# Eight-stage fp32 model kernel: the split of the seventh and last stages' weights into fp16 halves is done by GpSimd in the first stage, and the seventh stage spreads reciprocals as two fp16 parts

## The chip, the cores and the metric

One core of a Trainium2 chip. The metric is the device time of one launch in microseconds; lower is better.

## The reference, cut to what matters

Four layers over x of shape (4, 512, 256), each an attention against a context and then a feed-forward part. The change touches the weights of two stages: the multi-query attention of the last layer (stage 7 of 8) with its parallel feed-forward part, and the mixture of eight experts behind it (stage 8).

```python
# stage 1: sigmoid attention of layer 0, 16 heads of 16
# stage 7: per batch of 512 tokens; 16 heads of 64, one key and one value head
xn  = layer_norm(layer_norm(x))            # gains and offsets applied
q   = xn @ Wq                              # (512, 1024)
k, v = cn @ Wkv[:, :64], cn @ Wkv[:, 64:]  # cn: the normalised context
p   = softmax(q_h @ k.T * 64 ** -0.5 + mask)      # for each head
att = concat_h(p @ v) @ Wout
ffn = (silu(gate) * up) @ W2               # gate, up from xn @ W1
x   = x + att + ffn
# stage 8: two of eight experts for each token, w1, w3, w2 of every expert
```

## The kernel before, in words

Eight stages run one after another, each with its own tiles and semaphores. A stage ends with a barrier of all engines (`Stage.__exit__`, L44), so that no engine begins the next stage before every engine, and what it waits for itself, is done. Each engine has a queue that it works through in program order. Batches are b = 0 to 3, with 512 tokens in four tiles of 128.

Several stages multiply fp32 values as two fp16 parts: hi is the value cast to fp16, lo is the value minus hi, cast to fp16; a product is hi*hi + hi*lo + lo*hi (`three`, L3267 in the seventh stage). So weights must be split into such parts once.

**The first stage** (`sigmoid_attention_stage`, names l0x_...). Per batch there are 16 steps (four groups of heads by four tiles of keys). In each, TensorE makes scores (L361) and weighs the values (L375), and ScalarE takes the sigmoid from PSUM (L410). Tasks for the next batch (keys, values, tokens, queries) are put beside these steps, and VectorE takes their results out of PSUM. GpSimd casts and subtracts the contexts of three batches (L282, L284), folds them (L520, L521), and then computes the inverse standard deviations as a power (`Norm.pool`, L137): for each of them it waits for VectorE's variance (L124), and VectorE's scaling (L130) waits for it. Four of these are `norm`; three are `weights_norm`, for the token weights that are computed in this stage for the next. `weights.weigh` writes its products into a tile `junk`, which nobody reads. SyncE issues the loads, the last of them early in the stage.

**The seventh stage** (`parallel_attention_stage`, names l3x_...). At its start SyncE loads wq, w1, wout and w2 as fp32 into tiles that are used later for other things. ScalarE casts all four (L3425), VectorE subtracts for wq (L3584) and GpSimd for the others (L3248). Meanwhile VectorE and GpSimd normalise, TensorE turns tokens and context (L155), and makes keys (L3298) and values (L3305). Per batch the projections follow (L3267), and then 64 units of attention (a head by a tile of queries), in groups of four: scores (L3341, L3344), mask and maximum on VectorE (L3566), the exponential on ScalarE (L3470), transposes on TensorE (L3354), copies by ScalarE (L3479) or VectorE (L3577), and the weighing of the values (L3370). VectorE inverts the sums of a group (`invert`, L3541). TensorE spreads these reciprocals over the rows (`spread_inv`, L3383): a reciprocal, broadcast over 64 columns, is the stationary operand and the identity the moving one, both fp32, four matmuls a group. ScalarE copies the result (`keep`, L3458), and VectorE scales the output by it (L3548). GpSimd splits that output (L3238, L3240). Parts of the next batch's norms lie among VectorE's units.

Among its other work in this stage GpSimd also splits the weights of the last stage (`WeightSplit`): 32 chunks of 1088 columns, eight a batch. Each is a load (L3094), a cast (L3108), a subtraction (L3110) and a store into `l3f_parts` in DRAM (L3112), all issued from GpSimd's own queue.

```python
def chunk(self, pool, c):
    ...
    G.tensor_copy(hi, raw).then_inc(self.hi_made, 1)
    pool.wait_ge(self.hi_made, c + 1)
    G.tensor_tensor(lo, raw, hi, ALU.subtract).then_inc(self.lo_made, 1)
```

Of the kernel before, what the change touches and what calls it, by code (L numbers as in the profile page):

```python
# [13 lines left out]
ALU = mybir.AluOpType  # L14
# [3 lines left out]
F16 = mybir.dt.float16  # L18
# [139 lines left out]

def sigmoid_attention_stage(core, keys, weights):
# [36 lines left out]
    with Stage(core, "l0x") as st:  # L196
        norm, weights_norm = Norm(st), Norm(st, "_weights")
        junk = st.sb("junk", [P, B - 1, TT, D])
        raw = {n: st.sb(f"{n}_raw", [P, DC, cols]) for n, cols in (("wk", HG * P), ("wv", D), ("wq", HG * P))}
        wk, wv, wq = (st.sb(n, [P, 2, *raw[n].shape[1:]], F16) for n in ("wk", "wv", "wq"))  # L200
        wo = st.sb("wo", [P, DC, D])
# [33 lines left out]
        def _(sp):  # L235
# [27 lines left out]
            context(3)  # L263

        @block.gpsimd
        def _(pool):
# [147 lines left out]
        def _(dve):  # L414
# [59 lines left out]
            for b, start in ((0, 2 * PAIRS + 9), (1, 3 * PAIRS + 9), (2, 3 * PAIRS + 13)):  # L474
# [3 lines left out]
                             start + 2: lambda b=b: (dve.wait_ge(xa_ready, b + 1), weights.weigh(b, junk[:, b], weighed))}  # L478
# [2595 lines left out]
class WeightSplit:  # L3074

    E, COLS = 8, 4352  # L3080
    CUTS = 4
    M = COLS // CUTS
    PER = E * CUTS // B
    ALL = E * CUTS

    def __init__(self, st):
        self.nc, self.dram = st.nc, st.core.dram
        self.raw, self.parts = st.sb("raw", [P, 2, self.M]), st.sb("raw_parts", [P, 2, 2, self.M], F16)
        self.raw_in = [st.sem(f"raw_in{i}") for i in range(2)]
        self.parts_out = [st.sem(f"parts_out{i}") for i in range(2)]  # L3090
        self.hi_made, self.lo_made = st.sem("split_hi_made"), st.sem("split_lo_made")

    def load(self, pool, c):
        pool.dma_start(self.raw[:, c % 2, :], self.dram["l3f_weights"][c // self.CUTS, :,  # L3094
                                                                       (c % self.CUTS) * self.M:(c % self.CUTS + 1) * self.M]
                       ).then_inc(self.raw_in[c % 2], 16)

    def chunk(self, pool, c):
        G = self.nc.gpsimd
        i = c % 2  # L3100
        if c + 1 < self.ALL:
            self.load(pool, c + 1)
        raw, hi, lo = self.raw[:, i, :], self.parts[:, i, 0, :], self.parts[:, i, 1, :]
        pool.wait_ge(self.raw_in[i], c // 2 * 16 + 16)
        if c >= 2:
            pool.wait_ge(self.parts_out[i], c // 2 * 16)
        pool.nop(nofuse=True)
# [630 lines left out]
```

## Time and profile before

| | |
|---|---|
| time before, median of 3 runs | 1864.82 us (1859.22 to 1869.31) |
| profiled execution, own time | 1864.95 us |
| its span | 1863.1 us |
| TensorE matmul busy | 1561.5 us (84%) |
| VectorE busy | 1029.6 us (55%) |
| ScalarE busy | 846.8 us (45%) |
| GpSimd busy | 531.8 us (29%) |
| mean granted TensorE clock | 0.916 of full speed |

The span runs from the first to the last instruction of the slowest core; the execution's own time is a little longer. Busy time is summed over instructions; for TensorE the ends of matmuls are modelled, so that consecutive ones overlap in the records and a busy TensorE is not one at its peak. In the rows, PE is TensorE's matmul, PEld its weight load, DVE is VectorE, ACT is ScalarE, POOL is GpSimd, SPq is SyncE issuing transfers. A share over the whole span mixes eight stages with different limits.

### The profile page before, as it was taken

Reading aid. Unit: us, or ns where it says so; the run is one execution under the profiler, and the core shown is the slowest. Engines: PE = TensorE matmul, PEld = TensorE weight load, DVE = VectorE, ACT = ScalarE, POOL = GpSimd, SP = SyncE. Lnnn points to the kernel's source line nnn. Section 1 sums busy time; section 2 is a strip of 40 time slices with the busy share of each in tenths; the row PEclk is TensorE's granted clock in tenths of the full one; section 3 lists DMA queues with packets and bytes.
Section 4 is the critical chain, followed back from the end, with each engine's and each line's share of the span. In section 5 each row is a group of like instructions: output and inputs, shape, how many; then the busy total and the mean of one; then the engine's idle time right before and its main releaser. Section 6 shows DMA issues by size and latency. Waiting matters only on the chain. (4 is left out here: it accounts for less than half of the span.)

```text
span 1863.1 us, 30267 instructions
## 1 busy us (share of the span) xinstructions
PE 1561.5 (84%) x10502; PEld 1036.1 (56%) x10502; DVE 1029.6 (55%) x2714; ACT 846.8 (45%) x1757; POOL 531.8 (29%) x573
## 2 busy tenths in 40 slices
PE   5999887783568588957999999999999945999994
PEld 2232476561256356744557466656746724888883
DVE  6444555557782652356773685486366365444443
ACT  2767423133510112315773676377377412555551
POOL 3100110001240073424182065028205415333321
PEclk8999896895899899987999999999999977999997
DMA  3000200201061036853032023003202114777775
GB/s 127 1 1 1 92 12 1 91 1 47 1 224 40 25 106 195 249 190 137 6 140 83 1 94 125 11 25 133 84 1 97 61 54 153 235 237 236 235 227 170
DMA packets 90015, 183.79 MB, mean 99 GB/s; under 512 B 10624, under 2 KB 56576, under 8 KB 89544
## 3 DMA queue, kind: packets, MB, share of 16 engines
q1 hardware_dynamic: 72360, 123.76, 20.5%
q0 software_dynamic: 17536, 58.51, 9.1%
q8 instruction: 67, 1.10, 0.2%
q14 instruction: 52, 0.43, 0.1%
HBM read 143.91 MB, written 44.40 MB: 101 GB/s over the span
## 5 line engine op out<-in xcount | busy, mean ns | idle before, releaser
L3470 ACT ACTIVATE l3x_prob<-l3x_biased,l3x_neg_max 128x512 f32<-128x512 f32 x256 | 183.9, 721 | 38.6 <-DVE l3x_neg_max L3566 35.3
L3566 DVE CUSTOM_DVE_ANT_0 l3x_biased<-ps,l3x_mask 128x512 f32<-128x512 f32 x256 | 173.5, 681 | 14.9 <-PE ps L3344 8.6
L2925 PE MATMUL ps<-l3f_x_hi,l3f_w 128*128 128x256 f16 x1012 | 171.3, 274 | 3.8 <-DVE l3f_x_lo L3052 2.4
L410 ACT ACTIVATE l0x_prob<-ps 128x1024 f32<-128x1024 f32 x128 | 122.4, 1028 | 70.3 <-PE ps L361 70.3
L3354 PE MATMUL ps<-ident,l3x_prob 128*128 128x128 f32 x1024 | 143.3, 284 | 1.4 <-ACT l3x_prob L3470 1.4
L2925 PE MATMUL ps<-l3f_x_lo,l3f_w 128*128 128x256 f16 x506 | 138.7, 274 | 0.0
L3479 ACT ACTIVATE l3x_probT<-ps 128x512 f32<-128x512 f32 x192 | 112.3, 587 | 44.5 <-PE ps L3354 44.2
L3370 PE MATMUL ps<-l3x_probT,l3x_v 128*64 128x256 f32 x1024 | 124.6, 385 | 5.0 <-ACT l3x_probT L3479 5.0
L3354 PEld LDWEIGHTS ps<-ident,l3x_prob 128*128 128x128 f32 x1024 | 112.5, 143 | 28.2 <-issue 22.2
L3041 DVE TENSOR_TENSOR l3f_h<-l3f_silu,ps 128x256 f32<-128x256 f32 x115 | 48.3, 421 | 140.6 <-ACT l3f_silu L2990 140.6
L2925 PEld LDWEIGHTS ps<-l3f_x_hi,l3f_w 128*128 128x128 f16 x1012 | 99.5, 98 | 18.5 <-issue 4.3
L2883 POOL DMA_INDIRECT y_rows<-l3f_y,l3f_y_no x46 | 45.4, 988 | 181.2 <-ACT l3f_y L2999 174.2
L2939 PE MATMUL ps<-l3f_w,l3f_h_hi 128*128 128x256 f16 x552 | 96.2, 274 | 0.0
L3370 PEld LDWEIGHTS ps<-l3x_probT,l3x_v 128*64 128x64 f32 x1024 | 67.8, 136 | 47.3 <-issue 12.0
L3577 DVE COPY l3x_probT<-ps 128x512 f32<-128x512 f32 x64 | 44.2, 691 | 89.6 <-PE ps L3354 88.8
L2990 ACT ACTIVATE l3f_silu<-ps 128x256 f32<-128x256 f32 x138 | 52.7, 382 | 81.8 <-PE ps L2925 80.2
L3341 PE MATMUL ps<-l3x_k_hi,l3x_q 128*128 128x512 f16 x256 | 78.3, 388 | 13.4 <-DVE l3x_neg_max L3566 13.1
L3267 PE MATMUL ps<-l3x_x_hi,l3x_w 128*128 128x512 f16 x256 | 81.9, 381 | 0.0
L3110 POOL TENSOR_TENSOR l3x_raw_parts<-l3x_raw,l3x_raw_parts 128x1088 f16<-128x1088 f32 x32 | 72.2, 2256 | 2.7
L375 PE MATMUL ps<-l0x_prob,l0x_v 128*32 128x512 f32 x512 | 68.0, 604 | 2.9 <-DVE l0x_oT L457 2.5
L3238 POOL CAST l3x_o_hi<-l3x_o 128x256 f16<-128x256 f32 x64 | 27.8, 435 | 132.3 <-DVE l3x_o L3548 132.3
L3444 ACT ACTIVATE l3x_q<-ps 64x512 f16<-64x512 f32 x64 | 37.8, 591 | 61.0 <-PE ps L3267 60.6
(629 smaller groups left out, 3545.5 us busy)
## 6 DMA issues: line engine op xcount, KB each, us to landing
l3f_w<-l3f_parts SPq DMA_DIRECT2D x23, 1408.0 KB
l3f_w<-l3f_parts SPq DMA_DIRECT2D x23, 768.0 KB, 6.4
l3x_raw<-in_l3f_weights POOLq DMA_DIRECT2D x32, 544.0 KB, 3.9
l3f_parts<-l3x_raw_parts POOLq DMA_DIRECT2D x32, 544.0 KB, 3.2
l2f_w<-in_l2f_w SPq DMA_DIRECT2D x46, 256.0 KB, 3.1
xs_rows<-in_blank_rows SPq DMA_DIRECT2D x1, 5934.0 KB, 28.0
l2f_xs<-xs_rows SPq DMA_DIRECT2D x23, 258.0 KB, 3.2
l2f_y_in<-y_rows SPq DMA_DIRECT2D x8, 512.0 KB, 6.9
```

The source lines that it names most:

```text
L375: last = nc.tensor.matmul(ps[r:r + 32, AV_BANK, :], v[:, b % 2, j, g % 2 * 8 + g // 2 * 4 + head, :, :], prob[:, n % KEPT, head, :], start ...
L410: nc.scalar.activation(prob[:, n % KEPT, 2 * h:2 * h + 2, :], ps[:, bank:bank + 2, :], ACT.Sigmoid, scale=0.25).then_inc(prob_ready, 1)
L2925: last = nc.tensor.matmul(ps[:, f % RING, g * N:(g + 1) * N], w13[:, i, part, c * 2 * F + at:c * 2 * F + at + P], x[:, i, c, :], start=(n ...
L2939: last = nc.tensor.matmul(ps[:, 4 + i, j * D:(j + 1) * D], hT[0:m, i, f, j * P:(j + 1) * P], w2[0:m, i, part, f * D:(f + 1) * D], start=(n ...
L3110: G.tensor_tensor(lo, raw, hi, ALU.subtract).then_inc(self.lo_made, 1)
L3267: last = nc.tensor.matmul(out, a, b, start=(begin and n == 0), stop=(end and n == len(passes) - 1))
L3341: nc.tensor.matmul(ps[:, (u + i) % 3, :], q2[:, 2 * hp + i, tile], k_hi[:], start=True, stop=False)
L3354: last = nc.tensor.transpose(ps[:, turned_bank(unit), s * P:(s + 1) * P], prob[:, unit % 4, s * P:(s + 1) * P], core.ident[:])
L3370: last = nc.tensor.matmul(ps[rows, av_bank(group), 0:HALF].rearrange("p (j q) -> p j q", j=2), v[:, s, :], probT[:, group % 2, :, i, s * P ...
L3470: nc.scalar.activation(prob[:, unit % 4, :], biased[:, unit % 4, :], ACT.Exp, scale=-1.0, bias=neg_max[:, u // 4, u % 4:u % 4 + 1], accum_ ...
L3479: nc.scalar.activation(prob_slot(made), ps[:, turned_bank(made), :], ACT.Copy).then_inc(copied[0], 1)
L3566: V.tensor_tensor_reduce(out=biased[:, unit % 4, :], in0=ps[:, u % 3, :], in1=mask[:, u % 8 // 2, :], scale=-1.0, scalar=3.0e38, op0=ALU.a ...
```

## The change

A new `WeightSplit` stands in the first stage. It takes the weights of the seventh stage, laid out as one array `l3x_weights` of 10240 columns, in 20 pieces of 512 columns, and those of the last stage in 64 pieces of 544 columns. Its rings have three pieces. SyncE now issues the loads and the stores, after its other transfers of the stage; GpSimd does a cast and a subtraction for each piece, with the pieces placed between its power operations, and 26 of the 84 behind the last of them. SyncE stays in the stage until the last stores have landed.

In the seventh stage the fp16 parts are loaded straight into the weight tiles, and the casts, the subtractions and the chunks go. The reciprocals are multiplied by 4096 and split into two fp16 parts by two more VectorE operations per group; `spread_inv` makes eight fp16 matmuls in place of four fp32 ones, two accumulated into each place, against an fp16 identity that GpSimd makes at the start of the stage; the copy on ScalarE divides by 4096. `junk` now lies on two raw weight tiles of the first stage and one tile of its own, to make room.

```diff
+class WeightSplit:
+    RING, M = 3, 544
+    L3X = (("wq", 2048), ("w1", 4096), ("wout", 2048), ("w2", 2048))
+    L3X_M = 512
+    E, COLS = 8, 4352
...
+    def load(self, sp, c):
+        cols, source, _ = self.chunks[c]
+        if c >= self.RING:
+            sp.wait_ge(self.lo_made, c - self.RING + 1)
+        sp.dma_start(self.raw[:, c % self.RING, 0:cols], source).then_inc(self.raw_in[c % self.RING], 16)
+
+    def store(self, sp, c):
+        cols, _, target = self.chunks[c]
+        sp.wait_ge(self.lo_made, c + 1)
+        sp.dma_start(target, self.parts[:, c % self.RING, :, 0:cols]).then_inc(self.parts_out[c % self.RING], 16)
+
+    def sync(self, sp):
+        for c in range(self.RING):
+            self.load(sp, c)
+        for c in range(self.all):
+            self.store(sp, c)
+            if c + self.RING < self.all:
+                self.load(sp, c + self.RING)
+        for i in range(self.RING):
+            sp.wait_ge(self.parts_out[i], 16 * len(range(i, self.all, self.RING)))
+
+    def pool_chunks(self, pool, first, last):
+        G = self.nc.gpsimd
+        for c in range(first, last):
...
+            pool.wait_ge(self.raw_in[i], turn * 16 + 16)
+            if turn:
+                pool.wait_ge(self.parts_out[i], turn * 16)
+            pool.nop(nofuse=True)
+            G.tensor_copy(hi, raw).then_inc(self.hi_made, 1)
+            pool.wait_ge(self.hi_made, c + 1)
+            G.tensor_tensor(lo, raw, hi, ALU.subtract).then_inc(self.lo_made, 1)
...
@@ sigmoid_attention_stage, SyncE @@
             context(3)
+            split.sync(sp)
@@ sigmoid_attention_stage, GpSimd @@
             fold(2)
             fold(3)
+            split.pool_chunks(pool, 0, 12)
             norm.pool(pool, 2)
+            split.pool_chunks(pool, 12, 32)
             norm.pool(pool, 3)
-            for b in range(B - 1):
-                weights_norm.pool(pool, b)
+            split.pool_chunks(pool, 32, 40)
+            weights_norm.pool(pool, 0)
+            split.pool_chunks(pool, 40, 56)
+            weights_norm.pool(pool, 1)
+            split.pool_chunks(pool, 56, 58)
+            weights_norm.pool(pool, 2)
+            split.pool_chunks(pool, 58, split.all)
@@ parallel_attention_stage, SyncE @@
-            for n, (_, raw) in raws.items():
-                source = dram[f"l3x_{n}"].rearrange("(c p) n -> p c n", p=P)
-                sp.dma_start(raw.rearrange("p (c n) -> p c n", c=source.shape[1]), source).then_inc(raw_in[n], 16)
+            at = 0
+            for dst, (n, cols) in zip((wq, w1, wout, w2), WeightSplit.L3X):
+                sp.dma_start(dst[:], dram["l3x_parts"][:, :, at:at + cols]).then_inc(w_in[n], 16)
+                at += cols
@@ GpSimd @@
-            for n, name in enumerate(("w1", "wout", "w2")):
-                w, raw = raws[name]
-                pool.wait_ge(raw_hi, n + 2)
-                G.tensor_tensor(w[:, 1, :], raw, w[:, 0, :], ALU.subtract).then_inc(others_split, 1)
-            split.load(pool, 0)
+            G.tensor_copy(ident_half[:], core.ident[:]).then_inc(ident_ready, 1)
             for b in range(B):
                 if b + 1 < B:
                     norms(b + 1)
-                for c in range(split.PER):
-                    split.chunk(pool, b * split.PER + c)
-                    for g in range(c * GROUPS // split.PER, (c + 1) * GROUPS // split.PER):
-                        parts(b * GROUPS + g)
-            split.finish(pool)
+                for g in range(GROUPS):
+                    parts(b * GROUPS + g)
@@ TensorE, spread_inv @@
                 for j in range(2):
                     at = HALF + j * P
-                    for i in range(2):
...
-                                                inv[:, group % GROUPS, unit:unit + 1].to_broadcast([P, HD]), core.ident[:],
-                                                start=True, stop=True, tile_position=(0, i * HD))
+                    for part in range(2):
+                        for i in range(2):
...
+                                                    inv_parts[:, part, group % GROUPS, unit:unit + 1].to_broadcast([P, HD]),
+                                                    ident_half[:], start=(part == 0), stop=(part == 1),
+                                                    tile_position=(0, i * HD))
@@ ScalarE @@
-            for n, (w, raw) in raws.items():
-                act.wait_ge(raw_in[n], 16)
-                nc.scalar.activation(w[:, 0, :], raw, ACT.Copy).then_inc(raw_hi, 1)
...
-                nc.scalar.activation(inv_cols[:, group % 2, :], ps[:, av_bank(group), HALF:S], ACT.Copy
-                                     ).then_inc(inv_kept, 1)
+                nc.scalar.activation(inv_cols[:, group % 2, :], ps[:, av_bank(group), HALF:S], ACT.Copy,
+                                     scale=1.0 / LIFT).then_inc(inv_kept, 1)
@@ VectorE @@
-                V.reciprocal(inv[:, g, :], total[:, g, :]).then_inc(inv_ready, 1)
+                V.reciprocal(inv[:, g, :], total[:, g, :]).then_inc(inv_made, 1)
+                dve.wait_ge(inv_made, group + 1)
+                hi, lo = inv_parts[:, 0, g, :], inv_parts[:, 1, g, :]
+                V.tensor_scalar(hi, inv[:, g, :], LIFT, None, ALU.mult).then_inc(inv_hi, 1)
+                dve.wait_ge(inv_hi, group + 1)
+                V.scalar_tensor_tensor(out=lo, in0=inv[:, g, :], scalar=LIFT, in1=hi, op0=ALU.mult, op1=ALU.subtract
+                                       ).then_inc(inv_ready, 1)
...
-            dve.wait_ge(raw_hi, 1)
-            V.tensor_tensor(wq[:, 1, :], raws["wq"][1], wq[:, 0, :], ALU.subtract).then_inc(wq_split, 1)
```

## Rows read from the trace of the kernel before

**Rows 1.** The page's first line.

```profile
span 1863.1 us, 30267 instructions
```

**Rows 2.** Windows: busy of PE, PEld, DVE, ACT, POOL, clock, DMA share, GB/s.

```profile
160.00:180.00 20.00, 19.30 (x159) 4.55 (x161) 8.62 (x20) 15.04 (x17) 0.00 (x0) 1.00 0.00 1
...
848.00:860.00 12.00, 9.38 (x29) 5.96 (x28) 6.40 (x5) 6.10 (x5) 10.96 (x2) 0.50 0.53 181
```

**Rows 3.** Timeline of GpSimd, first stage: start us, duration us.

```profile
63.78 1.28 POOL L521 TENSOR_TENSOR l2x_folded<-l0x_ctxT 128x512 f32<-128x512 f32 x1
86.95 1.02 POOL L137 TENSOR_TENSOR l0x_rstd<-l0x_var,neg_half 128x4 f32<-128x4 f32 x1 [21.90 <-DVE l0x_var L124]
133.09 1.01 POOL L137 TENSOR_TENSOR l0x_rstd<-l0x_var,neg_half 128x4 f32<-128x4 f32 x1 [45.12 <-DVE l0x_var L124]
...
194.91 1.01 POOL L137 TENSOR_TENSOR l0x_rstd_weights<-l0x_var_weights,neg_half 128x4 f32<-128x4 f32 x1 [36.02 <-DVE l0x_var_weights L124]
201.56 1.01 POOL L137 TENSOR_TENSOR l0x_rstd_weights<-l0x_var_weights,neg_half 128x4 f32<-128x4 f32 x1 [5.65 <-DVE l0x_var_weights L124]
```

**Rows 4.** Timeline of VectorE, its first work in the second stage.

```profile
211.86 1.40 DVE L117 BATCH_NORM_STATS2 l0f_bn<-x_sb 128x6 f32<-128x256 f32 x4 [0.97 <-PEq L44]
```

**Rows 5.** Timeline of GpSimd in the seventh stage.

```profile
929.82 1.10 POOL L3108 CAST l3x_raw_parts<-l3x_raw 128x1088 f16<-128x1088 f32 x1
931.01 2.26 POOL L3110 TENSOR_TENSOR l3x_raw_parts<-l3x_raw,l3x_raw_parts 128x1088 f16<-128x1088 f32 x1
...
935.40 0.39 POOL L3238 CAST l3x_o_hi<-l3x_o 128x256 f16<-128x256 f32 x1
935.87 0.67 POOL L3240 TENSOR_TENSOR l3x_o_lo<-l3x_o,l3x_o_hi 128x256 f16<-128x256 f32 x1
936.49 0.58 POOL L3094 DMA_DIRECT2D l3x_raw<-in_l3f_weights  x1
```

**Rows 6.** Issues of DMA (KB, us to landing); then SyncE's timeline.

```profile
l2f_w<-in_l2f_w SPq DMA_DIRECT2D x46, 256.0 KB, 3.1
xn_rows<-l3f_kept_rows SPq DMA_DIRECT2D x4, 512.0 KB, 3.0
...
216.05 0.47 SPq L736 DMA_DIRECT2D l0f_wk<-in_l0f_wk  x1
```

**Rows 7.** Timelines of VectorE and TensorE at the seventh stage's start.

```profile
844.00 2.29 DVE L3584 TENSOR_TENSOR l3x_wq<-l3x_biased,l3x_wq 128x2048 f16<-128x2048 f32 x1
...
854.21 3.85 DVE L3514 TENSOR_TENSOR l3x_x_lo<-l3x_xnT,l3x_x_hi 128x1024 f16<-128x1024 f32 x1 [4.26 <-ACT l3x_x_hi L3433]
...
853.58 3.51 PE L3305 MATMUL ps<-l3x_wv,l3x_cnT 128*128 128x64 f32 x16
858.81 0.58 PE L3267 MATMUL ps<-l3x_x_hi,l3x_wq 128*128 128x512 f16 x1 [1.72 <-DVE l3x_k_lo L3517]
```

**Rows 8.** Timeline of TensorE: a group of the seventh stage; a bf16 row.

```profile
904.88 0.61 PE L3383 MATMUL ps<-ident,l3x_inv 128*64 128x128 f32 x8
905.41 1.09 PE L3354 MATMUL ps<-ident,l3x_prob 128*128 128x128 f32 x8
...
479.78 0.62 PE L1521 MATMUL ps<-l1f_ident,l1f_xq 128*128 128x128 bf16 x8 [0.55 <-DVE l1f_xq L1617]
480.24 0.59 PE L1531 MATMUL ps<-l1f_xqT,l1f_gateT 128*128 128x512 bf16 x2
```

**Rows 9.** Timeline of VectorE in the seventh stage.

```profile
837.22 0.17 DVE L124 TENSOR_SCALAR l3x_var_ctx<-l3x_mv_ctx 128x4 f32<-128x4 f32 x1
837.43 1.38 DVE L130 TENSOR_SCALAR l3x_xn<-x_sb,l3x_mv,l3x_rstd 128x256 f32<-128x256 f32 x4
...
938.60 3.47 DVE L130 TENSOR_SCALAR l3x_xn<-l3x_xn,l3x_mv_again,l3x_rstd_again 128x256 f32<-128x256 f32 x4
```

**Rows 10.** Waits of TensorE and VectorE, 848 to 1498 us: us, times, longest.

```profile
PE ps L3341 <- DVE l3x_neg_max L3566: 13.1, 11, 2.2
...
DVE l3x_probT L3577 <- PE ps L3354: 88.8, 49, 2.3
```

More of the change, by code:

```diff
@@ L156, in transpose_tokens, with __init__, cuts @@
     last.then_inc(inc, 1)
+class WeightSplit:
[3 more added lines that the diff above has]
+    E, COLS = 8, 4352
+    def __init__(self, st):
+        self.nc, dram = st.nc, st.core.dram
+        self.raw, self.parts = st.sb("raw_ring", [P, self.RING, self.M]), st.sb("parts_ring", [P, self.RING, 2, self.M], F16)
+        self.raw_in = [st.sem(f"raw_in{i}") for i in range(self.RING)]
+        self.parts_out = [st.sem(f"parts_out{i}") for i in range(self.RING)]
+        self.hi_made, self.lo_made = st.sem("split_hi_made"), st.sem("split_lo_made")
+        def cuts(total, size):
+            return [slice(at, at + size) for at in range(0, total, size)]
+        self.chunks = [(self.L3X_M, dram["l3x_weights"][:, at], dram["l3x_parts"][:, :, at])
+                       for at in cuts(sum(cols for _, cols in self.L3X), self.L3X_M)]
+        self.chunks += [(self.M, dram["l3f_weights"][e, :, at], dram["l3f_parts"][e, :, :, at])
+                        for e in range(self.E) for at in cuts(self.COLS, self.M)]
+        self.all = len(self.chunks)
+    def load(self, sp, c):
[19 more added lines that the diff above has]
+        for c in range(first, last):
+            i, turn = c % self.RING, c // self.RING
+            cols = self.chunks[c][0]
+            raw, hi, lo = self.raw[:, i, 0:cols], self.parts[:, i, 0, 0:cols], self.parts[:, i, 1, 0:cols]
+            pool.wait_ge(self.raw_in[i], turn * 16 + 16)
[5 more added lines that the diff above has]
+            G.tensor_tensor(lo, raw, hi, ALU.subtract).then_inc(self.lo_made, 1)
@@ L3137, in parallel_attention_stage @@
     HALF = S // 2
+    LIFT = 4096.0
     LAG_T, LAG_ACT, LAG_DVE, LAG_O, LAG_S, LAG_R = 3, 2, 3, 8, 9, 11
@@ L3377, in spread_inv @@
                 pe.wait_ge(inv_ready, group + 1)
+                if group == 0:
+                    pe.wait_ge(ident_ready, 1)
                 for j in range(2):
                     at = HALF + j * P
[L3380 to L3385 removed]
+                    for part in range(2):
+                        for i in range(2):
+                            rows = slice(i * HD, (i + 1) * HD)
+                            unit = 2 * j + i
+                            last = nc.tensor.matmul(ps[rows, av_bank(group), at:at + P],
+                                                    inv_parts[:, part, group % GROUPS, unit:unit + 1].to_broadcast([P, HD]),
+                                                    ident_half[:], start=(part == 0), stop=(part == 1),
+                                                    tile_position=(0, i * HD))
                 last.then_inc(inv_spread, 1)
```

70 lines of the change are left out of this document (16 added, 54 removed).

## The prediction

> **What bounds the kernel now.** I read the page first for the size of the whole: a span of 1863.1 us, with the profiled execution at 1864.95 us, so 1.85 us lie around the span [rows 1]. The median of the three runs shown is 1864.82 us, 0.13 us below the profiled one, so a sum made against the profiled execution can stand for the median as it is.
>
> The stages run one after another with a barrier of all engines between them, so a stage is worth what its last engine makes it, and each has to be read by itself. The table by windows, for a stretch in the middle of the first stage, shows TensorE at 19.30 of 20 us, ScalarE at 15.04, VectorE at 8.62 and GpSimd at nothing [rows 2]. This stage is paced by TensorE and ScalarE, and GpSimd looks free. The reader is to see more than the idle time, though: GpSimd's timeline tells when it becomes free and for how long. Its last long job begins at 63.78 and takes 1.28 us, so it is free from 65.06 us; after that come only five small power operations, each of which waits for VectorE's variances: at 86.95, 133.09, about 157.9, 194.91 and 201.56 [rows 3] (the third has no row of its own: the fourth's 36.02 us of idle time begin at its end, 158.89, and each takes 1.0). The stage ends at 210.89 us: VectorE's first instruction of the next stage starts at 211.86 after 0.97 us of waiting at the barrier [rows 4]. From 65.06 to 210.89 there are 145.8 us, which is what the change can fill at no cost.
>
> For the seventh stage I read the timelines of its start and of its steady part. In steady state TensorE goes without a gap from the weighing to the spreading of the reciprocals to the transposes [rows 8]. In the list of waits of that stage TensorE waited 13.1 us for VectorE's maxima, while VectorE waited 88.8 us for TensorE's transposes [rows 10]: TensorE is the bound there.
>
> **Part 1, the split that moves into the first stage.** It has 10240/512 = 20 pieces for the seventh stage and 8 x 4352/544 = 64 for the last, 84 in all; each is one cast and one subtraction on GpSimd. No row has these sizes, but two sizes of the same code stand on either side [rows 5]. At 256 columns the cast starts 0.47 us before its subtraction (935.40 to 935.87) and that 0.62 us before the next operation. At 1088 columns the cast takes 1.19 us start to start and the subtraction 2.26 us, or 2.21 start to start by the 0.05 us overlap seen at 256. A straight line gives, for 544 columns, 0.47 + 288/832 x 0.72 = 0.72 and 0.62 + 288/832 x 1.59 = 1.17, together 1.89 us; for 512 columns 0.69 + 1.11 = 1.80 us. I add 0.02 for waits already met: 1.91 and 1.82.
>
> Now the order that GpSimd's queue fixes. Twelve pieces of 512 from 65.1 end at 86.9, in time for the power at 86.95. Eight of 512 and twelve of 544 take 37.5 and end at 125.5; the queue then stands until 133.1, because the power is ahead of the next piece. Eight more end at 149.4 and it stands until 157.9; sixteen end at 189.5 and it stands until 194.9; two end at 199.7 and it stands until 201.6. Behind the last power there are still 84 - 58 = 26 pieces, 26 x 1.91 = 49.7 us. The VectorE work ahead of the last power comes some 2 us later than before, since it now runs beside GpSimd (part 4). So 201.6 + 2 + 1.0 + 49.7 = 254.3 us for the last subtraction. The last store must land before SyncE leaves the stage: xn_rows, 512 KB from SBUF, took 3.0 us [rows 6]. That makes 257.3 against 210.9 us, **+46.4 us**. Nothing hides it: ScalarE, TensorE and VectorE have no work left, and the next stage's loads on SyncE and everything else are behind the barrier. If the line were wrong by 10%, this term would move by 5 us.
>
> The transfers: each piece's store and the load of the piece three later go out in SyncE's queue, about 0.5 us each [rows 6], 1.0 us within a period of 1.9. A load waits behind its store, so it goes out some 0.6 us after the subtraction and must have landed two pieces (3.8 us) later. 256 KB loads landed in 3.1 us [rows 6], 3.7 in sum. That just fits; it is a rival below. The moved weights' own loads into the seventh stage have the same bytes as before (two halves of two bytes).
>
> TensorE stands idle some 46 us more, and it starts the next stage at the lower of its two levels: in the first work of the seventh stage, behind such a border, the granted clock was 0.50 (1.2 GHz) over 12 us [rows 2]. It stood idle at this border before too, so only a part is new: **+1 us**, between 0 and 5.
>
> **Part 2, the head of the seventh stage.** Removed: VectorE's split of wq, 2.29 us (844.00), which stands ahead of the copies of the turned tokens; ScalarE's four casts ahead of x_hi; GpSimd's three subtractions, beside which x_lo took 3.85 us at 854.21 [rows 7]. The first projection started at 858.81. What is late next is TensorE's own chain of turning, keys and values, whose last part began at 853.58 and took 3.51 us, at 1.2 GHz. It follows the copies. These began when the split was done, at 846.2; the transposes that they need would have let the first of them begin a little over a microsecond sooner (I estimate 1.1 us: half of the split's time, since the turning of the tokens ran beside it). And the gap of 1.72 us behind the values, where TensorE waited for k_lo behind the slow x_lo, closes. 1.1 + 1.7, about **-3 us**. The new waits for loaded weights cost nothing: these loads go out as before and no cast follows them. Were this cover gone, each us late would cost one.
>
> **Part 3, the spreading of the reciprocals.** Before, four fp32 matmuls a group appear as eight records; from their start at 904.88 to the next transposes at 905.41 are 0.53 us [rows 8]. After, eight fp16 matmuls with the same 64 columns of weights. The nearest 16-bit row is eight bf16 matmuls of 128 columns in the fourth stage: from 479.78 to the next form at 480.24, 0.46 us, 58 ns each [rows 8], with 128 columns of weights and no two side by side. That is the upper bound. The lower one takes each fp16 record at half an fp32 one, since a product now has two passes where it had two slower ones: 0.53/2 = 0.27 us. I take 0.36, midway: two halves of the array work side by side, as before, but what a weight load costs need not halve. 0.53 - 0.36 = 0.17, times 64 groups, **-11 us** (between -4 and -17), since nothing else bounds the group. The price on VectorE: two more small operations per group, at 0.21 us start to start [rows 9], 0.42 us. They lie in its 88.8/64 = 1.4 us of slack per group [rows 10], but not in the fifteen or so groups in which it also does a part of the next batch's norms, of 1.4 to 2 us: there I count 0.2 us each, **+3 us**. ScalarE's copy with a scale costs as before; the half identity is made once, on an idle GpSimd.
>
> **Part 4, contention.** In the seventh stage the same four tensor_scalars took 1.38 us at 837.43 with GpSimd idle, and 3.47 us at 938.60 beside its subtraction [rows 9]; VectorE's lateness there made TensorE wait. Two such places in each of three batches fall away, about 0.7 us of TensorE's wait each: **-4 us**. In the first stage six such groups now meet it, under TensorE's pace except at the end; that is the 2 us above. By the Trainium skill (GPSIMD Engine Reference, Key points) GpSimd shares its SBUF interfaces with VectorE and conflicts with operations in a two-port mode or with two SBUF inputs. By it these places cost what the rows show, and no copy from PSUM suffers.
>
> **Sum.** +46.4 + 1 - 3 - 11 + 3 - 4 = +32.4; 1864.95 + 32.4 = **1897 us**, 1.7% slower. GpSimd's work was hidden in the seventh stage and costs more where it is put than the seventh stage can give back.
>
> **Rivals.**
> A (forecast), 1882 to 1909: the spreading's bounds (-6, +7) and the split's 10% (5).
> B: the ring of three binds. A piece then waits for its load, and a period is a third of (subtraction to landed load + own work). At 5.0 us from subtraction to landed load that is 2.3 us. The last 26 pieces cost 10 us more: 1907, and up to 6 more if the pieces ahead make the power at 133.09 late, which VectorE and then TensorE would feel. For it: loads and stores share one queue; against: landings of 3.1 us.
> C: the fp16 spreading is no cheaper, since eight weight loads and eight matmuls step as slowly as before: 0.53 us, so +11, 1908. For it: there are as many records as before. Against: the bf16 row. The Trainium skill (TensorE: Matmul & The Clock Gate, Back-to-back issue gap) puts a stream of weight load and matmul at about 81 ns for 128 columns, 0.65 us for eight; by it the spreading would cost more than before, 1916 in all. The bf16 row here has 58 ns.
> D: the seventh stage gives all that its rows allow: the whole 13.1 us of waits for the maxima, 17 for the spreading, 3 at the head, and VectorE's extra work hidden. 47.4 - 33 = +14, 1879. Only with the split also 10% cheaper does it come within what can be told from no change.
> E (other side): the next stage isn't held by GpSimd's tail. Then the 46.4 fall away and it is 1850, faster. It decides as soon as less than 15 us of the tail are on the path. Against: the barrier in the exit of a stage is of all engines, and SyncE waits for the last stores. That the move does nothing (the split stays hidden in both places) is the same case.
>
> **How the numbers follow.** A 0.70, B 0.12, C 0.09, D 0.05, E 0.04. The predicted time is A's. The range 1880 to 1913 holds A, C and most of B. A measurement of this kernel can just tell 0.5% (9.3 us) from no change. Slower by more than that: A, B and C, 0.91; within it: D with a cheaper split, 0.05; faster: E, 0.04.
>
> **What would show it.** In the changed profile: GpSimd's last subtraction of the first stage at some 254 us and the next stage's first VectorE work at some 258; 45 us in which TensorE, ScalarE and VectorE are idle; piece to piece 1.9 us (2.3 would be B, with GpSimd's waits put down to the load or the store); the first projection 3 us sooner within its stage; the eight spreading records in 0.3 to 0.4 us; no tensor_scalar of 0.6 us or more in the seventh stage. The prediction is wrong if the pieces go much faster than the two sizes say, or if the next stage starts before GpSimd is done.

## The result and the profile after

The changed kernel takes 1902.91 us (median of 4 runs, 1899.29 to 1908.22) against 1867.07 for the kernel before on the same chip (4 runs, 1859.22 to 1869.69): a ratio of 1.0201, with a 95% interval of 1.0159 to 1.0244. It is slower by 35.8 us. The forecast was 1897, and 1880 to 1913 as the range. The profiled execution took 1908.22 us and is the slowest of the four, which matters below.

```profile
span 1906.4 us, 30650 instructions
```

I cut both traces at the barriers between the stages. Lengths in us, from the records on either side of each barrier:

| stage | 1 | 2 | 3 | 4 | 5 | 6 | 7 | 8 |
|---|---|---|---|---|---|---|---|---|
| before | 211.2 | 140.7 | 66.0 | 108.1 | 87.2 | 216.9 | 667.1 | 365.1 |
| after | 271.9 | 141.2 | 65.0 | 108.0 | 90.1 | 217.1 | 646.8 | 365.5 |

The first stage costs 60.7 us and the seventh gives 20.3 back. The fifth, which the change doesn't touch, is 2.9 longer. In the profiles of all kernels here it has two lengths, 87.0 to 87.9 (eight of them) and 90.1 to 90.3 (the change and e5), so that isn't the change's.

**The tail of the first stage.** GpSimd's timeline of the changed kernel, from its first piece to its last (start, duration; the idle time before it in brackets). It answers to [rows 3], in which the same powers stand at 86.95, 133.09, 194.91 and 201.56:

```profile
66.42 0.61 POOL L214 CAST l0x_parts_ring<-l0x_raw_ring 128x512 f16<-128x512 f32 x1
67.11 1.17 POOL L216 TENSOR_TENSOR l0x_parts_ring<-l0x_raw_ring,l0x_parts_ring 128x512 f16<-128x512 f32 x1
...
90.67 1.02 POOL L137 TENSOR_TENSOR l0x_rstd<-l0x_var,neg_half 128x4 f32<-128x4 f32 x1
...
138.55 1.01 POOL L137 TENSOR_TENSOR l0x_rstd<-l0x_var,neg_half 128x4 f32<-128x4 f32 x1 [4.66 <-DVE l0x_var L124]
...
206.25 1.01 POOL L137 TENSOR_TENSOR l0x_rstd_weights<-l0x_var_weights,neg_half 128x4 f32<-128x4 f32 x1 [8.33 <-DVE l0x_var_weights L124]
...
215.22 1.01 POOL L137 TENSOR_TENSOR l0x_rstd_weights<-l0x_var_weights,neg_half 128x4 f32<-128x4 f32 x1 [4.13 <-DVE l0x_var_weights L124]
...
259.08 0.64 POOL L214 CAST l0x_parts_ring<-l0x_raw_ring 128x544 f16<-128x544 f32 x1 [0.28 <-DMA l0x_raw_ring<-in_l3f_weights]
259.79 1.21 POOL L216 TENSOR_TENSOR l0x_parts_ring<-l0x_raw_ring,l0x_parts_ring 128x544 f16<-128x544 f32 x1
...
266.99 0.64 POOL L214 CAST l0x_parts_ring<-l0x_raw_ring 128x544 f16<-128x544 f32 x1 [0.19 <-DMA l0x_raw_ring<-in_l3f_weights]
267.70 1.21 POOL L216 TENSOR_TENSOR l0x_parts_ring<-l0x_raw_ring,l0x_parts_ring 128x544 f16<-128x544 f32 x1
```

Two things are to be read here. The last power now starts at 215.22 instead of 201.56. And from its end, 216.23, to the last subtraction's, 268.91, lie 52.7 us: 26 pieces at 2.03 us. VectorE's timeline shows its last work of the stage and its first of the next; the second row answers to [rows 4], where the idle time was 0.97:

```profile
231.27 0.42 DVE L521 TENSOR_TENSOR x_sb<-x_sb,ps 128x256 f32<-128x256 f32 x1 [0.44 <-PE ps L418]
272.65 1.41 DVE L117 BATCH_NORM_STATS2 l0f_bn<-x_sb 128x6 f32<-128x256 f32 x4 [40.95 <-PEq L44]
```

The table by windows (columns as in [rows 2]) shows a stretch of the stage's middle and then these 40 us, in which only GpSimd and the DMA queues work:

```profile
160.00:180.00 20.00, 16.43 (x115) 4.88 (x108) 14.44 (x30) 10.15 (x11) 15.18 (x17) 0.91 0.53 162
232.00:272.00 40.00, 0.00 (x0) 0.00 (x0) 0.00 (x0) 0.00 (x0) 33.17 (x37) 0.52 0.81 253
```

The first row is the surprise. In the same 20 us [rows 2] has TensorE at 19.30, VectorE at 8.62 and a granted clock of 1.00. Now TensorE has 16.43 and VectorE 14.44. The work ahead of the last power doesn't lie under TensorE's pace. VectorE's timeline from that stretch shows why:

```profile
165.12 3.94 DVE L130 TENSOR_SCALAR l0f_xa<-x_sb,l0x_mv_weights,l0x_rstd_weights 128x256 f32<-128x256 f32 x4 [0.46 <-POOL l0x_rstd_weights L137]
168.99 0.14 DVE L133 COPY l0x_bn_weights<-l0x_mv_weights 128x1 f32<-128x1 f32 x1
169.16 0.42 DVE L521 TENSOR_TENSOR x_sb<-x_sb,ps 128x256 f32<-128x256 f32 x1
...
169.84 1.43 DVE L712 SCALAR_TENSOR_TENSOR l0x_wk_raw<-l0f_xa,l0f_rw 128x256 f32<-128x256 f32 x1
```

The four scalings take 3.94 us instead of the 1.38 of an undisturbed four, much as the held four of [rows 9] did, and the weighing (L712) takes up to 1.43 us instead of 0.42. The addition out of PSUM between them keeps its 0.42 us. The Trainium skill (GPSIMD Engine Reference, Key points) names VectorE's two-port modes and operations with two SBUF inputs as what conflicts with GpSimd; the trace agrees, with 0.42 us for the one PSUM operand and up to 1.43 us for the weighing. The view by source line has the scalings of the token weights from 60 to 216 us (min/median/max ns; the changed kernel's last four start behind 216). In the changed kernel:

```profile
L130 DVE TENSOR_SCALAR l0f_xa<-x_sb,l0x_mv_weights,l0x_rstd_weights x8: 701/1050/1384, 165.1 to 209.9; 128x256 f32<-128x256 f32 x8
```

and in the kernel before:

```profile
L130 DVE TENSOR_SCALAR l0f_xa<-x_sb,l0x_mv_weights,l0x_rstd_weights x12: 407/409/414, 158.9 to 203.7; 128x256 f32<-128x256 f32 x12
```

**The seventh stage.** TensorE's timeline there answers to [rows 7] and [rows 8]. Its first projection starts 24.4 us after the stage's border instead of 28.8, with no gap behind the values. The eight spreading records start 0.33 us ahead of the next transposes instead of 0.53:

```profile
915.87 2.00 PE L3322 MATMUL ps<-l3x_wv,l3x_cnT 128*128 128x64 f32 x16
917.71 0.38 PE L3284 MATMUL ps<-l3x_x_hi,l3x_wq 128*128 128x512 f16 x1
...
967.39 0.39 PE L3401 MATMUL ps<-l3x_ident_half,l3x_inv_parts 128*64 128x128 f16 x8
967.72 1.09 PE L3369 MATMUL ps<-ident,l3x_prob 128*128 128x128 f32 x8
969.42 0.60 PE L3356 MATMUL ps<-l3x_k_hi,l3x_q 128*128 128x512 f16 x2 [0.61 <-DVE l3x_neg_max L3590]
```

The head has a second gain, and it is in the clock. TensorE's first work of the stage comes 14 us behind the border in both kernels. Behind it TensorE stood idle for 1.23 us between the two turnings and for 1.72 behind the values before, and for 0.21 and not at all after. The windows of the first projections, before and after, show that the kernel before still makes them at the lower level (0.50, 1.2 GHz) and the changed kernel at the upper one (1.00, 2.4 GHz):

```profile
858.50:862.50 4.00, 3.69 (x9) 1.31 (x10) 0.49 (x2) 0.92 (x2) 4.00 (x2) 0.50 0.00 0
917.50:925.00 7.50, 7.50 (x38) 3.54 (x38) 3.12 (x6) 4.25 (x6) 0.00 (x0) 1.00 0.01 3
```

The last row of TensorE's timeline shows the price of the new spreading: TensorE waits for a maximum. VectorE's timeline has the two small operations ahead of the next one:

```profile
958.80 0.17 DVE L3559 RECIPROCAL l3x_inv<-l3x_total 128x4 f32<-128x4 f32 x1
959.01 0.17 DVE L3562 TENSOR_SCALAR l3x_inv_parts<-l3x_inv 128x4 f16<-128x4 f32 x1
959.22 0.17 DVE L3564 SCALAR_TENSOR_TENSOR l3x_inv_parts<-l3x_inv,l3x_inv_parts 128x4 f16<-128x4 f32 x1
959.36 0.69 DVE L3590 CUSTOM_DVE_ANT_0 l3x_biased<-ps,l3x_mask 128x512 f32<-128x512 f32 x1
```

And the list of waits, 948 to 1520 us, answers to [rows 10] (us, times, longest). Early splitting no longer disturbs VectorE there, yet the total has hardly fallen from 13.1 and the number of waits rose from 11 to 16:

```profile
PE ps L3356 <- DVE l3x_neg_max L3590: 12.6, 16, 2.2
```

### The profile page after: what moved, and what is told of

Same layout as the page of the kernel before. It is cut to its first block and busy times, and to the rows that moved or that the text cites. A ratio compares the mean times of both kernels' runs of the same rounds, so it can differ in the third digit from the quotient of the medians.

```text
span 1906.4 us, 30650 instructions
## 1 busy us (share of the span) xinstructions
PE 1552.5 (81%) x10502; PEld 1027.5 (54%) x10502; DVE 1056.0 (55%) x2841; ACT 837.3 (44%) x1753; POOL 521.9 (27%) x611
## 5 line engine op out<-in xcount | busy, mean ns | idle before, releaser
L216 POOL TENSOR_TENSOR l0x_parts_ring<-l0x_raw_ring,l0x_parts_ring 128x544 f16<-128x544 f32 (+1 forms) x84 | 101.4, 1207 | 6.7
L3385 PEld LDWEIGHTS ps<-l3x_probT,l3x_v 128*64 128x64 f32 x1024 | 67.8, 136 | 47.3 <-issue 11.3
L3356 PE MATMUL ps<-l3x_k_hi,l3x_q 128*128 128x512 f16 x256 | 78.3, 388 | 12.6 <-DVE l3x_neg_max L3590 12.6
L137 POOL TENSOR_TENSOR l3x_rstd<-l3x_var,neg_half 128x4 f32<-128x4 f32 x4 | 4.1, 1016 | 230.9 <-DVE l3x_var L124 230.9
```

Of the source, the lines that this page charges most:

```text
L3356: nc.tensor.matmul(ps[:, (u + i) % 3, :], q2[:, 2 * hp + i, tile], k_hi[:], start=True, stop=False)
L3385: last = nc.tensor.matmul(ps[rows, av_bank(group), 0:HALF].rearrange("p (j q) -> p j q", j=2), v[:, s, :], probT[:, group % 2, :, i, s * P ...
```

## The experiments

Three questions were open. Is the tail what costs? What delays the last power? And what does each part of the seventh stage's change give? The theory was that GpSimd's pieces beside VectorE's scalings delay the powers, and that the pieces left behind the last power are on the path whole. The rivals were that the spreading brings nothing or more than thought, and that the tail isn't what holds the stage.

The table holds what the profiles of all kernels showed. "Powers" is the time from the first stage's second power to its last: it leaves out what already differed before any piece ran (the second power stood between 44.8 and 47.6 us, the unchanged first stage of e1 included). "Attention" is the time in the seventh stage from the first scores to the last spreading. All in us; the ratio is to the kernel before on the same chip.

| kernel | ratio (95%) | powers | stage 1 ends | stage 7 | attention |
|---|---|---|---|---|---|
| before | 1 | 156.7 | 211.2 | 667.1 | 583.2 |
| the change | 1.0201 (1.0159–1.0244) | 169.0 | 271.9 | 646.8 | 569.3 |
| e1_spread_only | 0.9966 (0.9954–0.9977) | 156.7 | 213.9 | 659.6 | 575.8 |
| e2_seventh_only | 0.9947 (0.9926–0.9968) | 158.1 | 215.2 | 653.1 | 575.8 |
| e3_no_tail | 0.9941 (0.9921–0.9962) | 165.3 | 222.6 | 642.9 | 567.0 |
| e4_guarded | 1.0195 (1.0174–1.0216) | 160.0 | 266.0 | 645.2 | 569.6 |
| e5_seventh_guarded_late | 0.9906 (0.989–0.9923) | 157.1 | 214.2 | 649.5 | 570.9 |
| e6_no_tail_guarded | 0.9907 (0.989–0.9923) | 160.6 | 220.2 | 646.6 | 569.2 |
| e7_fp32_spread | one run, 1910.49 us | 165.6 | 268.9 | 654.2 | 576.7 |
| e8_ring_of_four | one run, 1893.58 us | 166.5 | 265.0 | 645.3 | 569.6 |

### e1: the spreading alone

The kernel before with part 3 only:

```
-V.reciprocal(inv[:, g, :], total[:, g, :]).then_inc(inv_ready, 1)
+V.reciprocal(inv[:, g, :], total[:, g, :]).then_inc(inv_made, 1)
...
+V.tensor_scalar(hi, inv[:, g, :], LIFT, None, ALU.mult).then_inc(inv_hi, 1)
...
+V.scalar_tensor_tensor(out=lo, in0=inv[:, g, :], scalar=LIFT, in1=hi, op0=ALU.mult, op1=ALU.subtract)
...
-last = nc.tensor.matmul(..., inv[...].to_broadcast([P, HD]), core.ident[:], start=True, stop=True, ...)
+for part in range(2):
+    last = nc.tensor.matmul(..., inv_parts[:, part, ...].to_broadcast([P, HD]), ident_half[:], ...)
```

> The kernel before with the fp16 spreading alone (two more VectorE operations a group, eight fp16 matmuls in place of four fp32). The profile of the change shows the spreading at 0.32 us instead of 0.54 a group, 13.6 us over 64 groups. Theory: TensorE bounds the attention, so nearly all of it is kept, less some 3 us where VectorE also does the norms of the next batch: 10 to 13 us faster than before (ratio 0.993 to 0.995), the first stage unchanged at 211 us. Rival: VectorE's 0.4 us a group eats the gain, within 4 us of before.

It came to 1862.74 us against 1868.89, 6.2 us faster. TensorE saved 0.537 - 0.324 = 0.213 us in each of 64 groups, 13.6 us, but its attention got only 7.4 us shorter. So neither theory held whole: the spreading is cheaper, and 6.2 us of that turn into waits.

### e2: only the seventh stage's weights are split in the first stage

The change with the last stage's 64 pieces taken out; they are split in the seventh stage as 32 of 1088 columns, at the places of the kernel before:

```
+del self.chunks[20:]
...
 split.pool_chunks(pool, 0, 12)
 norm.pool(pool, 2)
-split.pool_chunks(pool, 12, 32)
+split.pool_chunks(pool, 12, split.all)
 norm.pool(pool, 3)
-split.pool_chunks(pool, 32, 40)
...
+for c in range(8):
+    split.chunk(pool, done)
...
+    for g in range(2 * c, 2 * c + 2):
+        parts(b * GROUPS + g)
```

> The change, but the first stage splits only the 20 pieces of the seventh stage's weights (12 ahead of the third power, 8 behind it); the last stage's weights are split in the seventh stage as before, 32 chunks at the same places. Theory (tail and held VectorE operations): there is no tail, and of VectorE's scalings of the first stage only the one behind the third power meets pieces, so the first stage is longer by 3 to 5 us; the seventh gives 6 at its head and 10 to 13 at the spreading: 12 to 15 us faster than before. Rival (GpSimd's work or its transfers slow the first stage in proportion to the pieces, 20 of 84 of 61 us): the first stage 14 us longer, and no change against before.

11.0 us faster than before, 1 us short of the theory's 12 to 15; that it would change nothing is out. Attention is the same 575.8 as in e1, so the early chunks' disturbance is untouched and the 6.5 us between the two seventh stages lie ahead of the first scores. The head's gain thus comes with the moved weights alone: the first scores stand 61.8 us behind the border before and in e1, and 55.3 here.

### e3: no tail

58 pieces as in the change, none behind the last power; the 26 that are left are 13 chunks of the old size in the last three or four groups of each batch of the seventh stage:

```
+del self.chunks[58:]
...
-split.pool_chunks(pool, 58, split.all)
...
 for g in range(GROUPS):
     parts(b * GROUPS + g)
+    if g >= GROUPS - [3, 3, 3, 4][b]:
+        split.chunk(pool, done)
...
```

> The change without the 26 pieces behind the last power; their columns are split in the seventh stage as 13 chunks of 1088 in the last groups of each batch. The 58 other pieces stay in the first stage. Theory: the first stage loses its tail but keeps the held VectorE operations: it ends some 14 us later than before (about 225 us) instead of 61; the seventh stage keeps its 20 us of gain, less 1: 5 to 8 us faster than before, 42 to 46 faster than the change. Rival: the delay comes with the whole amount of work and not from the tail: still 20 us or more slower than before.

1856.73 us: 46.2 us faster than the change (e4, which keeps the tail and ran on the same chip beside it, is 47.3 slower) and 12.2 faster than before, better than expected. The stage now ends when VectorE does, with a wait of 1.03 us at the border where the change had 40.95:

```profile
211.70 1.01 POOL L137 TENSOR_TENSOR l0x_rstd_weights<-l0x_var_weights,neg_half 128x4 f32<-128x4 f32 x1 [4.13 <-DVE l0x_var_weights L124]
...
221.90 0.42 DVE L521 TENSOR_TENSOR x_sb<-x_sb,ps 128x256 f32<-128x256 f32 x1 [0.44 <-PE ps L418]
223.35 1.41 DVE L117 BATCH_NORM_STATS2 l0f_bn<-x_sb 128x6 f32<-128x256 f32 x4 [1.03 <-PEq L44]
```

That shows the tail to be the loss. The run also tells something on the powers. Up to 200 us it has the same pieces in the same order as the change, yet its powers take 165.3 us and not 169.0. The windows of TensorE tell them apart. In the changed kernel's profile, behind two stalls (5.66 of 8 us, 1.79 of 4 us busy) the granted clock is 0.57 and 0.65 for a few us:

```profile
92.00:100.00 8.00, 5.66 (x48) 1.82 (x47) 6.66 (x9) 4.77 (x5) 7.36 (x10) 1.00 0.78 244
100.00:104.00 4.00, 4.00 (x26) 1.03 (x25) 0.75 (x2) 0.26 (x1) 3.60 (x5) 0.57 0.89 285
...
172.00:176.00 4.00, 1.79 (x16) 0.58 (x13) 2.76 (x6) 1.94 (x2) 3.84 (x5) 0.92 0.88 256
176.00:180.00 4.00, 4.00 (x22) 0.78 (x21) 1.44 (x2) 0.45 (x1) 3.74 (x5) 0.65 0.89 280
```

In e3's profile TensorE stalls much the same (6.09 of 8 us busy) and the clock stays at 1.00:

```profile
92.00:100.00 8.00, 6.09 (x52) 2.15 (x50) 6.23 (x9) 4.75 (x5) 7.37 (x10) 1.00 0.80 244
100.00:104.00 4.00, 4.00 (x38) 1.52 (x36) 1.51 (x4) 1.94 (x2) 3.70 (x5) 1.00 0.88 280
160.00:180.00 20.00, 16.37 (x127) 4.88 (x120) 14.79 (x31) 11.22 (x13) 16.96 (x19) 1.00 0.63 188
```

Three profiles with the same scalings held and no such drop (e3, e7, e8) have 165.3 to 166.5. So holding costs 8.5 to 9.8 us up to the last power. The other 2.5 to 3.7 us in this one execution go with the drops of the clock: by the two rows an estimate of 4 x 0.43 + 4 x 0.35 = 3.1 us. No run takes the drops away by themselves.

### e4: the pieces wait until VectorE's scaling is done

All 84 pieces, but behind each power GpSimd stands until VectorE has used its result:

```
 norm.pool(pool, 2)
+pool.wait_ge(xn_ready, 3)
 split.pool_chunks(pool, 12, 32)
 norm.pool(pool, 3)
+pool.wait_ge(xn_ready, 4)
 split.pool_chunks(pool, 32, 40)
 weights_norm.pool(pool, 0)
+pool.wait_ge(weighed, 1)
...
+pool.wait_ge(weighed, 2)
...
+pool.wait_ge(weighed, 3)
```

> The change with a wait on GpSimd behind each power, until VectorE's scaling (and, for the token weights, the weighing) that uses it is done; the number of pieces and their order are unchanged. Theory: VectorE's scaling and weighing were held by GpSimd's pieces (3.9 instead of 1.4 us for four), so they return to 0.34 us each, the last power comes at 203 instead of 215 us, and the first stage ends at 262 instead of 272 us in spite of the waits: 8 to 11 us faster than the change. Rival: the 13.7 us by which the last power is late come from the transfers or from pieces that stand ahead of a power in the queue: the last power stays at 213 or later, and the time stays or rises by 3 us.

By source line, the scalings are back at 0.41 us:

```profile
L130 DVE TENSOR_SCALAR l0f_xa<-x_sb,l0x_mv_weights,l0x_rstd_weights x12: 407/412/418, 159.9 to 207.9; 128x256 f32<-128x256 f32 x12
```

The transfers aren't what held them. In the window of the four scalings behind the power at 197.51, GpSimd stands, the DMA share is 0.88, and the four take 1.39 us in VectorE's timeline:

```profile
198.60:199.90 1.30, 1.30 (x16) 0.19 (x16) 1.30 (x5) 0.92 (x1) 0.00 (x0) 1.00 0.88 262
```

The powers take 160.0 us instead of 169.0 (instead of about 166 at a full clock). That shows what delays them: GpSimd's pieces beside VectorE's scalings and weighing. The 3.3 us that are left against before's 156.7 are of another kind. In the changed kernel four of the five powers behind the first piece waited 4.1 to 8.3 us for VectorE's variance; here four of the five follow a piece without idle time, as the last does, so that pieces stand ahead of them in GpSimd's queue:

```profile
204.59 1.22 POOL L216 TENSOR_TENSOR l0x_parts_ring<-l0x_raw_ring,l0x_parts_ring 128x544 f16<-128x544 f32 x1
205.77 1.01 POOL L137 TENSOR_TENSOR l0x_rstd_weights<-l0x_var_weights,neg_half 128x4 f32<-128x4 f32 x1
```

But the runs came to 1904.06 us, no faster than the change where 8 to 11 us were expected. GpSimd's timeline shows where the gain goes; the piece now starts 3.72 us later, and behind the last power 3.2 us later, where the wait is the tail's:

```profile
158.90 1.01 POOL L137 TENSOR_TENSOR l0x_rstd_weights<-l0x_var_weights,neg_half 128x4 f32<-128x4 f32 x1 [1.99 <-DVE l0x_var_weights L124]
163.63 0.64 POOL L214 CAST l0x_parts_ring<-l0x_raw_ring 128x544 f16<-128x544 f32 x1 [3.72 <-DVE l0x_wk_raw L717]
```

From the last power to the stage's end are 60.2 us, where e7 (no guard, full clock) has 55.8: 4.4 us are given back. Against e7's powers of 165.6 the guard gains 5.6, and 1.2 us are left. As the stage ends with GpSimd, holding GpSimd up for VectorE's sake gives back nearly all that it gains.

### e5: only the seventh stage's weights, guarded, and late chunks

e2 with one guard, and with the last stage's 32 chunks moved to the last eight groups of each batch, where VectorE prepares no norms:

```
 norm.pool(pool, 2)
+pool.wait_ge(xn_ready, 3)
 split.pool_chunks(pool, 12, split.all)
...
-for c in range(8):
-    split.chunk(pool, done)
...
+for g in range(GROUPS):
+    parts(b * GROUPS + g)
+    if g >= GROUPS - 8:
+        split.chunk(pool, done)
...
```

> Only the seventh stage's 20 pieces in the first stage, with GpSimd waiting behind the third power until VectorE's scaling is done; the last stage's 32 chunks in the seventh stage, but each batch's eight behind its groups 8 to 15, after VectorE has scaled the next batch's norms. Theory: nothing is held in either stage. First stage within 2 us of before, counted from where its scoring starts; from first scores to the last spreading 567 to 570 us instead of the 576 that it took with the chunks in the first groups (583 before); in all 18 to 22 us faster than before (ratio 0.988 to 0.990). Rival (chunks cost wherever they stand in the seventh stage): 576 us there, and 11 to 13 us faster in all.

1852.33 us against 1868.88: 16.6 us faster, less than the 18 to 22 expected. Attention falls from e2's 575.8 to 570.9, just above the 567 to 570 expected, and by the place of the chunks alone, since the scalings hardly meet a piece there any more (the longest of the re-norming takes 0.44 us, before 2.07; of the context's 0.77, before 1.29). That chunks cost the same wherever they stand is out.

### e6: no tail, guarded

e3 with e4's guards, except the last:

```
+pool.wait_ge(xn_ready, 3)
...
+pool.wait_ge(xn_ready, 4)
...
+pool.wait_ge(weighed, 1)
...
+pool.wait_ge(weighed, 2)
```

> 58 pieces in the first stage with the waits behind the powers, no tail, 13 chunks in the last groups of the seventh stage. Theory: as above, with a first stage 2 to 5 us longer than before because some pieces stand ahead of a power that is ready: 16 to 20 us faster than before, no better than with 20 pieces. Rival: fewer chunks in the seventh stage leave VectorE freer there, and this one is the faster by 5 us or more.

1851.23 us, 17.6 faster than before and the same as e5 within the intervals. Guards save the powers 165.3 - 160.6 = 4.7 us here and the stage ends 2.4 sooner than in e3, though its second power came 1.1 later. The first stage was expected to be 2 to 5 us longer than before and is 9.0, of which 2.7 are there before any piece runs. Both e5 and e6 beat the change and the kernel before. e5 splits less in the first stage; its powers take no more than before (157.1).

### e7: the change with the old fp32 spreading

e1's edit undone on the changed kernel:

```
-V.reciprocal(inv[:, g, :], total[:, g, :]).then_inc(inv_made, 1)
...
+V.reciprocal(inv[:, g, :], total[:, g, :]).then_inc(inv_ready, 1)
...
-ident_half[:], start=(part == 0), stop=(part == 1),
+core.ident[:], start=True, stop=True,
```

> The change with the fp32 spreading of before (four fp32 matmuls a group, no two extra VectorE operations). With no chunks in the seventh stage VectorE has room, so the fp16 spreading's 0.213 us a group should be seen almost whole: from first scores to the last spreading 569 us in the change, 580 to 583 here. If the two small VectorE operations cost as much as I took them for (3 us), 579 or less.

Attention is 576.7, not 580 to 583 and even under the 579 of the small operations' price: the spreading is worth 7.4 us here, as in e1, and the two small operations cost more than 3. TensorE's waits for the maxima (940 to 1525 us) are fewer without the two small operations:

```profile
PE ps L3356 <- DVE l3x_neg_max L3580: 8.7, 4, 2.2
```

Set beside the changed kernel's 12.6 in 16, this accounts for 3.9 of the 6.2 us that are lost. Taking all chunks out of the seventh stage is worth 583.2 - 576.7 = 6.5 us with fp32 spreading, and 575.8 - 569.3 = 6.5 with fp16. The two parts add up. Of these 6.5 us, 4.9 come from the place of the chunks alone (e5).

### e8: a ring of four

One scratch tile shares another's place, to make room:

```
-RING, M = 3, 544
+RING, M = 4, 544
...
-        st.sb("junk", [P, TT, D])]
+        raw["wk"][:].rearrange("p c (j d) -> p (c j) d", d=D)]
```

> The change with rings of four pieces instead of three (the third junk tile moved onto a raw weight tile to make room). If the pieces' 2.03 us in the tail are 1.88 of work and 0.15 of waiting for loads that SyncE's queue lets out late, the 26 take 49 us from the end of the last power instead of 52.7, and GpSimd waits for no load. If transfers are limited by their own rate, the period stays at 2.03.

The 26 pieces of the tail take 49.3 us instead of 52.7, 1.90 each, as expected, and GpSimd's waits for loads are gone from the tail's list, which for the change, 216 to 272 us, had

```profile
POOL l0x_parts_ring L214 <- DMA l0x_raw_ring<-in_l3f_weights: 2.1, 8, 0.4
```

So rival B's mechanism exists, at 0.13 us a piece and not at the 0.4 that it gave; e7, whose first stage is the change's, has 51.8 us for the same 26 pieces, so the ring of three costs 2.5 to 3.4 us in all. B's other consequence, pieces that make a power late, exists too. In the change the third power stands 44.4 us behind the second, directly behind a piece; here it is 42.1, as before, and waits for VectorE. It doesn't last: the last power comes no sooner (166.5). The one run's 1893.58 us is 5.7 us under the fastest of the change, more than the tail explains; one execution can't tell where the rest comes from.

## Why the prediction was right or wrong

The direction held and the median of 1902.91 us lies in the range, 6 above the forecast; the profiled execution, against which the terms are measured, is 11 above. The terms miss by more, and partly cancel, so a part of this closeness is luck.

- **The last power, "+2 us": the step that failed.** It was forecast for 203.6 and came at 215.22, 13.7 us later than before. Of this 1.4 us are there before any piece runs, 8.5 to 9.8 are held VectorE work (e3, e7, e8), and the rest goes with the clock's drops in the profiled execution. The prediction had the price in its own hands: [rows 9] has a scaling of four at 3.47 us instead of 1.38. It then put six such groups "under TensorE's pace except at the end". There are five, one behind each power from the third on, and four of them lie ahead of the last power: 4 x 2.09 = 8.4 us by its own rows. TensorE's pace doesn't cover them. The steps are chained through VectorE, TensorE lost some 3 us in the stretch of [rows 2], and the weighing behind each scaling, held up to 1.43 us an operation, wasn't counted. e4 shows the cause by taking it away: 5.6 us of the lateness go, and 3.3 remain, with pieces ahead of four of the five powers.
- **The 26 pieces, 49.7 us.** Measured 52.7. The own work is 1.90 a piece (e8), by the straight line 1.89 to 1.91; the ring adds 0.10 to 0.13 (e7 and the change). The cost of a size that no row has could be read from two that have.
- **The last store, 3.0 us.** From the last subtraction, 268.9, to the border, 271.9, 3.0.
- **"+1 us" for the clock behind the idle stretch.** The second stage is 0.5 us longer, and it varies from 138.1 to 141.2 us over all ten profiles with no tie to the tail.
- **The head, -3 us.** The first projection is 4.4 us sooner and the first scores 6.3. Both terms of the sum held: the values start 1.0 us sooner behind the border (1.1 forecast), the gap of 1.7 us behind them closed, and x_lo fell from 3.85 to 1.21 us. What wasn't counted is the clock: it is at the upper level from the first projection on, where the first nine stood at the lower one. The values take 2.00 us instead of 3.51, which is the rest of the 4.4, and the first projections step at 0.22 us instead of 0.43, which is the other 2.0 us up to the scores. e1, with the head unchanged, has neither gain.
- **The spreading, -11 us.** TensorE's part is -13.6 (0.324 us a group, against 0.36 taken and 0.27 as the lower bound). Rival C is out: eight fp16 records with 64-column weights step at 41 ns. The Trainium skill (TensorE: Matmul & The Clock Gate, Back-to-back issue gap) has some 81 ns for 128 columns; this form, with two halves of the array side by side, doesn't follow it, and the measured 41 ns decide.
- **VectorE's small operations, +3 us.** They cost 6.2. The slack of 1.4 us a group is a mean, and some groups have none: the waits for the maxima rose from 4 to 16 (e7 against the change).
- **Contention in the seventh stage, -4 us.** It is -6.5, both with and without the fp16 spreading; 4.9 of it are the held scalings meant here (e5), and the other 1.6 come only when the late chunks leave the stage too.
- **The seventh stage in sum**, -15, was -20.3. The first stage's +60.7 for +46.4 puts the forecast 14.3 us too low, the seventh's gain 5.3 us too high, and the fifth stage's own 2.9 come on top.
- **Rivals.** B is answered by e8. D's full recovery was too generous on the waits for the maxima. E fell with the 40.95 us for which VectorE waits at the border, and with e3, which took the tail away and gained 46.2 us.

Open: some 2.3 us of the small operations' 6.2 aren't in the waits for the maxima, and no run places them. What the clock's drops cost in an average run of the change isn't known, since only one of its executions has a profile; its being the slowest of four suggests less than 3.7.

## What to carry to other kernels

In a stage that ends with a barrier of all engines, an idle engine is free only until its last needed operation: work put behind that one is a tail of the stage, less what the other engines still have to do (some 10 us here, e3), so fill the gaps and leave the rest where it was (e3, e6). Before filling them, look what the neighbours do at the same time: pieces on GpSimd belong beside VectorE's work out of PSUM, not beside its scalings from SBUF to SBUF, and a move of place alone (e5) was worth 4.9 us where the faster spreading brought 7.4. A mean slack per group doesn't hide work that falls in the groups without slack.

## What the hardware showed that was not expected

- Beside GpSimd's casts and subtractions, VectorE's 128x256 scaling went from 0.41 to as much as 1.38 us and its weighing from 0.42 to 1.43, while what had a PSUM operand kept its 0.42 and 0.69 us. With GpSimd standing and the DMA share at 0.88, four scalings took 1.39 us, as undisturbed (e4).
- Behind a stall of TensorE inside an otherwise full stretch, the granted clock fell to 0.57 and 0.65 over 4 us in one execution, and stayed at 1.00 behind much the same stalls in three others.
- With TensorE's gaps at the seventh stage's head closed (1.23 and 1.72 us to 0.21 and none), the granted clock at the first projections was 1.00 instead of 0.50. That is an estimated 3.6 of the head's 6.3 us: what is left of them after 1.0 for the earlier start and 1.7 for the gap.
- Parts that no edit touched differ between executions: the first stage's second power came between 44.8 and 47.6 us, and the fifth stage took 87.0 to 87.9 or 90.1 to 90.3 us.
